# Expert weights split into high and low parts during the head phases and kept in DRAM, seven row buffers

### What does this kernel compute?

```python
x = x + attn(layernorm(x))        # 32 heads of 128; silu(qkv), blockwise decayed state, RMS norm, sigmoid gate, out_w
def ffn(x, W_gate, b_gate, W_e, b_e):
    logits = x @ W_gate + b_gate
    _, top_idx = jax.lax.top_k(logits, 2)
    y_all = relu(einsum('bsd,edh->bseh', x, W_e) + b_e)
    return take_along_axis(y_all, top_idx[..., None], axis=2).mean(axis=2)
x = x + ffn(layernorm(x), ...)
```

### What was edited?

In each of the 32 head phases one quarter of an expert's matrix (128 x 512) is loaded, its high part made on ScalarE, its low part on GpSimd, and both are stored to DRAM. After the heads all high parts (8 MB) and low parts (8 MB) are loaded whole: the high parts as `we` was, five experts' low parts once the last gate is applied, three more and the biases after the last output tile. The expert tiles index these with a register on TensorE; `expert_hi`, `expert_lo` and `rest_lo` are gone. The row buffers go from 4 to 7. Several small tensors are moved. The diff, cut to its core:

```diff
+AHEAD = 7
...
+        piece = sb("piece", [P, HID])
+        piece_hi = sb("piece_hi", [P, HID], F32R)
+        piece_lo = over("piece_lo", [P, HID], at_piece, F32R)
...
-        we = over("we", [P, EXPERTS, HC * HID], early)
+        weh, wel = (over(n, [P, EXPERTS, HC * HID], at, F32R) for n, at in (("weh", early), ("wel", at_lo)))
-        rows = [over(f"rows{j}", [P, ROW], at_rows + 4 * (HID + 8) * j) for j in range(4)]
-        weh = [over(f"weh{j}", [P, HC, HID], at, F32R) for j, at in enumerate((at_hi0, at_hi1, at_x))]
+        rows = [over(f"rows{j}", [P, ROW], at_rows + 4 * (HID + 8) * j) for j in range(AHEAD)]
...
@@ sync, phase @@
+                    need(sp, piece_sent, g.times(32))
+                    sp.dma_start(piece[:, :], experts[g.times(1)]).then_inc(piece_in, 16)
...
+                    sp.wait_ge(piece_hi_ready, g.times(1, 1))
+                    sp.dma_start(pieces_at[0][g.times(1)], piece_hi[:, :].bitcast(F32)).then_inc(piece_sent, 16)
+                    sp.wait_ge(piece_lo_ready, g.times(1, 1))
+                    sp.dma_start(pieces_at[1][g.times(1)], piece_lo[:, :].bitcast(F32)).then_inc(piece_sent, 16)
@@ sync, after the phases @@
+            sp.wait_ge(piece_sent, 32 * HEADS)
             for e in range(EXPERTS):
-                sp.dma_start(we[:, e, :], experts[e]).then_inc(we_in, 16)
+                sp.dma_start(*whole(weh, 0, e)).then_inc(weh_in, 16)
             sp.wait_ge(s_done, TILES * HEADS)
             sp.wait_ge(o_done, 2 * HEADS)
             sp.wait_ge(gt_ready, 2 * HEADS)
-            sp.dma_start(be[:, :, :].rearrange("p e h -> p (e h)"),
-                         b_exp.broadcast_to([P, EXPERTS * HID])).then_inc(be_in, 16)
+            sp.wait_ge(w_lo[1], HC * (WLAST - 1) + 1)
+            for e in range(LATE):
+                sp.dma_start(*whole(wel, 1, e)).then_inc(wel_in, 16)
             for t in range(TILES):
                 sp.wait_ge(x2_ready, t + 1)
                 sp.dma_start(out[t * P:(t + 1) * P, :], xs[:, t, :]).then_inc(out_sent, 16)
+            sp.wait_ge(y_done, PAIRED + TILES)
+            for e in range(LATE, EXPERTS):
+                sp.dma_start(*whole(wel, 1, e)).then_inc(wel_in, 16)
+            sp.dma_start(be[:, :, :].rearrange("p e h -> p (e h)"),
+                         b_exp.broadcast_to([P, EXPERTS * HID])).then_inc(be_in, 16)
...
-                if n >= 4:
-                    sp.wait_ge(f_added[(n - 4) % 3], 16 * landed(n - 4))
-                sp.dma_start(rows[n % 4][:, :], slots_at[at]).then_inc(rows_in[n % 4], 16)
+                if n >= AHEAD:
+                    sp.wait_ge(f_added[(n - AHEAD) % 3], 16 * landed(n - AHEAD))
+                sp.dma_start(rows[n % AHEAD][:, :], slots_at[at]).then_inc(rows_in[n % AHEAD], 16)
@@ gpsimd, phase @@
+                if project:
+                    pool.wait_ge(piece_hi_ready, g.times(1, 1))
+                    nc.gpsimd.tensor_tensor(piece_lo[:, :], piece[:, :], piece_hi[:, :].bitcast(F32),
+                                            ALU.subtract).then_inc(piece_lo_ready, 1)
...
             for n in range(SLOT_TILES):
-                if n >= 1:
-                    add_rows(n - 1)
-                if n + 2 < SLOT_TILES:
-                    rest_lo(n + 2)
-            add_rows(SLOT_TILES - 1)
+                add_rows(n)
@@ scalar, phase @@
+                    if project and s == 5:
+                        act.wait_ge(piece_in, g.times(16, 16))
+                        nc.scalar.activation(piece_hi[:, :], piece[:, :], ACT.Copy).then_inc(piece_hi_ready, 1)
@@ scalar and vector, expert tiles @@
-            expert_hi(0)
-            expert_hi(1)
...
-                if n + 2 < SLOT_TILES:
-                    expert_hi(n + 2)
...
-                if n + 2 < SLOT_TILES:
-                    held.append(expert_lo(n + 2))
@@ tensor, expert_tile @@
+                e = nc.tensor.value_load(slot_expert[0:1, n:n + 1], min_val=0, max_val=EXPERTS - 1)
                 if n == 0:
...
+                    pe.wait_ge(weh_in, 16 * EXPERTS)
+                    pe.wait_ge(wel_in, 16 * EXPERTS)
...
                 for c in range(HC):
-                    if c in (0, 2):
-                        pe.wait_ge(wel_ready, 2 * n + 1 + c // 2)
-                    if c == HC - 1:
-                        pe.wait_ge(wel_rest, n + 1)
+                    cols = slice(c * HID, (c + 1) * HID)
                     last = three(ps_out[n % 4][:, :], (gxh[n % 2][:, c, :], gxl[n % 2][:, c, :]),
-                                 (weh[n % 3][:, c, :], wel[n % 3][:, c, :]), c == 0, c == HC - 1)
+                                 (weh[:, e, cols], wel[:, e, cols]), c == 0, c == HC - 1)
```

More of the change, by code:

```diff
@@ L106, in layer @@
         kT0 = sb("kT0", [P, TOKENS])
-        at_split = here()
         gT0, qdT0 = (sb(n, [P, TOKENS]) for n in ("gT0", "qdT0"))
-        at_bias = here()
         qT1, kT1, gT1, qdT1 = (sb(n, [P, TOKENS]) for n in ("qT1", "kT1", "gT1", "qdT1"))
-        at_rows = here()
         raw1 = sb("raw1", [P, HC, WCOLS])
-        at_hi1 = here()
         wh1 = sb("wh1", [P, HC, WCOLS], F32R)
-        at_lo1 = here()
         wl1 = sb("wl1", [P, HC, WCOLS], F32R)
-        at_hi0 = here()
         gh = [sb(f"gh{j}", [P, TOKENS], F32R) for j in range(2)]
-        at_lo0 = here()
         gl = [sb(f"gl{j}", [P, TOKENS], F32R) for j in range(2)]
-        at_turned = here()
         v = sb("v", [P, TILES, 2 * HD])
@@ L126, in layer @@
         xs = sb("xs", [P, TILES, HID])
+        at_rows = here()
         yacc = sb("yacc", [P, TILES, ROW])
@@ L132, in layer @@
         sq = [sb(f"sq{j}", [P, HALF]) for j in range(2)]
+        at_gt = here()
         gt = [sb(f"gt{j}", [P, HALF]) for j in range(2)]
@@ L147, in layer @@
         blank = sb("blank", [P, ROW])
+        at_piece = here()
+        piece = sb("piece", [P, HID])
+        piece_hi = sb("piece_hi", [P, HID], F32R)
+        piece_lo = over("piece_lo", [P, HID], at_piece, F32R)
         wg = sb("wg", [P, HC, EXPERTS])
@@ L155, in layer @@
         lg = sb("lg", [P, 2, EXPERTS])
-        more = sb("more", [P, 2, EXPERTS, EXPERTS])
-        same = sb("same", [P, 2, EXPERTS, EXPERTS])
+        more, same = (over(n, [P, 2, EXPERTS, EXPERTS], at_gt + 4 * HALF + 8 * k * EXPERTS * EXPERTS)
+                      for k, n in enumerate(("more", "same")))
         rank = sb("rank", [P, 2, EXPERTS])
@@ L164, in layer @@
         ends = sb("ends", [P, EXPERTS])
-        past = sb("past", [P, SLOT_TILES, EXPERTS])
+        past = over("past", [P, SLOT_TILES, EXPERTS], at_gt)
         which = sb("which", [P, SLOT_TILES])
@@ L172, in layer @@
         after = [sb(f"after{j}", [P, SLOT_TILES], I32) for j in range(2)]
-        we = over("we", [P, EXPERTS, HC * HID], early)
-        gxh, gxl = ([over(f"{n}{j}", [P, HC, P], at_split + (2 * j + k) * 4 * HC * P, F32R) for j in range(2)]
-                    for k, n in enumerate(("gxh", "gxl")))
-        be = over("be", [P, EXPERTS, HID], at_bias)
-        rows = [over(f"rows{j}", [P, ROW], at_rows + 4 * (HID + 8) * j) for j in range(4)]
-        weh = [over(f"weh{j}", [P, HC, HID], at, F32R) for j, at in enumerate((at_hi0, at_hi1, at_x))]
-        wel = [over(f"wel{j}", [P, HC, HID], at, F32R)
-               for j, at in enumerate((at_lo0, at_lo1, at_x + 4 * HC * HID))]
-        xT = [over(f"xT{j}", [P, HC, P], at_turned + 4 * HC * P * j) for j in range(2)]
+        at_lo = early + 4 * EXPERTS * HC * HID
+        at_bias = at_lo + 4 * EXPERTS * HC * HID
+        weh, wel = (over(n, [P, EXPERTS, HC * HID], at, F32R) for n, at in (("weh", early), ("wel", at_lo)))
+        be = over("be", [P, EXPERTS, HID], at_bias)
+        xT = [over(f"xT{j}", [P, HC, P], at_bias + 4 * EXPERTS * HID + 4 * HC * P * j) for j in range(2)]
+        gxh, gxl = ([over(f"{n}{j}", [P, HC, P], at_x + (2 * j + k) * 4 * HC * P, F32R) for j in range(2)]
+                    for k, n in enumerate(("gxh", "gxl")))
+        rows = [over(f"rows{j}", [P, ROW], at_rows + 4 * (HID + 8) * j) for j in range(AHEAD)]
         z = gt
@@ L195, in layer @@
         slots_at = nc.dram_tensor("slots_at", (DUMMY + 1, P, ROW), F32).ap()
+        pieces_at = [nc.dram_tensor(n, (HEADS, P, HID), F32).ap() for n in ("pieces_hi", "pieces_lo")]
         slot_rows = slots_at.rearrange("n p c -> (n p) c")
@@ L205, in layer @@
         blanked = sem("blanked")
-        we_in = sem("we_in")
+        piece_in = sem("piece_in")
+        piece_hi_ready = sem("piece_hi_ready")
+        piece_lo_ready = sem("piece_lo_ready")
+        piece_sent = sem("piece_sent")
+        weh_in = sem("weh_in")
+        wel_in = sem("wel_in")
         be_in = sem("be_in")
@@ L253, in layer @@
         plan_ready = sem("plan_ready")
-        rows_in = [sem(f"rows_in{j}") for j in range(4)]
+        rows_in = [sem(f"rows_in{j}") for j in range(AHEAD)]
         gt_turned = sem("gt_turned")
@@ L257, in layer @@
         gxl_ready = sem("gxl_ready")
-        weh_ready = sem("weh_ready")
```

(51 more changed lines are left out.)

### What did one profiled run look like?

The page is one execution under the profiler, slowest core; times in us unless marked ns, Lnnn a source line. Parts: engine busy times, 40 slices in busy tenths (PEclk is TensorE's granted clock), DMA queues, the critical chain, the costliest instruction groups (busy, mean ns, idle before and its releaser), DMA issues.

```text
span 1352.3 us, 21753 instructions
## 1 busy us (share of the span) xinstructions
PE 1260.8 (93%) x7356; PEld 1094.3 (81%) x7356; DVE 557.2 (41%) x1124; ACT 490.3 (36%) x968; POOL 281.8 (21%) x216
## 2 busy tenths in 40 slices
PE   5999999999999999999999999999999999846773
PEld 4888888888888989898988888888888887635553
DVE  6233333333434243424333333333333334766773
ACT  3343333333333333333333333333333333435552
POOL 3211111111111111111111111111111111244553
PEclk9999999999999999999999999999999999958887
DMA  6111121111111111111111111111111114644553
GB/s 215 56 60 60 59 59 58 58 57 48 45 43 44 54 58 58 58 58 58 58 58 58 58 58 58 58 58 58 58 58 57 39 48 156 256 157 79 95 97 59
DMA packets 30943, 97.84 MB, mean 72 GB/s; under 512 B 3840, under 2 KB 8064, under 8 KB 25408
## 3 DMA queue, kind: packets, MB, share of 16 engines
q1 hardware_dynamic: 26208, 86.94, 20.2%
q0 software_dynamic: 4704, 10.52, 4.5%
HBM read 67.66 MB, written 29.79 MB: 72 GB/s over the span
## 4 chain that ended last, share of the span: by engine, by line
PE 86%; DVE 5%; DMA 4%; issue 2%; ACT 1%; SPq 0%; POOL 0%; POOLq 0%; DVEq 0%; ACTq 0%
PE ps_proj L963 14%; PE ps_proj L965 14%; PE ps_proj L964 13%; PE ps_vo L963 9%; PE ps_vo L965 9%; PE ps_vo L964 9%; PE ps_o L1032 4%; PE ps_s L990 4%; PE ps_o L1037 4%; PE ps_kv L1027 4%; PE ps_t L988 2%; DMA out<-sq,rows 2%; DVE wel L901 1%; DMA out<-relu,rows 1%; DMA rows<-slots_at 1%
## 5 line engine op out<-in xcount | busy, mean ns | idle before, releaser
L963 PE MATMUL ps_proj<-xl,wh 128*128 128x512 f32 x768 | 324.5, 423 | 1.9 <-DVE xl L703 1.9
L965 PE MATMUL ps_proj<-xh,wl 128*128 128x512 f32 x768 | 302.9, 394 | 0.0
L964 PE MATMUL ps_proj<-xh,wh 128*128 128x512 f32 x768 | 300.6, 391 | 0.0
L512 ACT ACTIVATE kn<-ps_t,cst 128x128 f32<-128x128 f32 x254 | 93.2, 367 | 517.9 <-PE ps_t L988 511.2
L745 DVE TENSOR_TENSOR pm<-ps_s,cst 128x128 f32<-128x128 f32 x254 | 74.0, 291 | 372.6 <-PE ps_s L990 372.1
L388 POOL TENSOR_TENSOR sqacc<-sqacc,sq 128x512 f32<-128x512 f32 x64 | 82.8, 1294 | 538.0 <-ACT sq L497 538.0
L400 POOL TENSOR_TENSOR qdT<-qT,cst 128x512 f32<-128x512 f32 x64 | 97.8, 1528 | 402.4 <-ACT qT L544 213.9
L965 PEld LDWEIGHTS ps_proj<-xh,wl 128*128 128x128 f32 x768 | 144.6, 188 | 33.7
L963 PEld LDWEIGHTS ps_proj<-xl,wh 128*128 128x128 f32 x768 | 145.7, 190 | 24.0 <-DVE xl L703 2.8
L964 PEld LDWEIGHTS ps_proj<-xh,wh 128*128 128x128 f32 x768 | 146.0, 190 | 22.7
L763 DVE SCALAR_TENSOR_TENSOR kv<-kv,cst,ps_kv 128x128 f32<-128x128 f32 x192 | 66.7, 347 | 222.7 <-PE ps_kv L1027 221.0
(11 more groups left out here) (177 smaller groups left out, 2009.7 us busy)
## 6 DMA issues: line engine op xcount, KB each, us to landing
raw<-weights SPq DMA_DIRECT2D x34, 1280.0 KB, 6.8
slots_at<-blank SPq DMA_DIRECT2D x65, 258.0 KB, 7.2
we<-experts SPq DMA_DIRECT2D x8, 1024.0 KB, 13.1
rows<-slots_at SPq DMA_DIRECT2D x23, 258.0 KB, 2.7
cst<-head_consts SPq DMA_DIRECT2D x32, 129.5 KB, 2.1
xs<-x SPq DMA_DIRECT2D x8, 256.0 KB, 6.9
be<-b_exp SPq DMA_DIRECT2D x1, 2048.0 KB, 10.4
out<-xs SPq DMA_DIRECT2D x8, 256.0 KB
```

The costliest lines, as they stand in the source:

```text
L512: nc.scalar.activation(kn[:, :], pst[:, 0:HD], ACT.Copy, scale=cst[prev][:, KD:KD + 1]).then_inc(kn_ready, 1)
L963: nc.tensor.matmul(ps, stat[0], mov[1], start=first, stop=False)
L964: nc.tensor.matmul(ps, stat[0], mov[0], start=False, stop=False)
L965: return nc.tensor.matmul(ps, stat[1], mov[0], start=False, stop=last)
```

### How fast was the old version?

| what | value |
| --- | --- |
| median of three runs | 1354.71 us |
| profiled execution: time, span | 1354.06 us, 1352.3 us |
| TensorE busy, share of the span | 1260.8 us, 93% |
| VectorE, ScalarE, GpSimd busy | 557.2, 490.3, 281.8 us |
| loads of `rows`, issue to landing, median | 2.7 us |
| adds into `out`, issue to landing, median | 4.8 us |
| first and last issue of an add into `out` | 1218.1 us, 1343.3 us |
| indirect stores of routed rows, issued | 1179.5 to 1201.7 us |
| expert weights in the trace, `we<-experts` | 8 loads of 1024 KB |

### What was expected?

It took TensorE to bound the head phases and a loop over four row buffers the expert tiles. 30 us less between adds, against 3 us of loads, 2 us of pieces and 2 us of register read and clocks, gave 1332 us, range 1315 to 1350.

### Did it help?

The kernel now needs 2.3% less time.

The changed kernel takes 1322.52 us (median of 4 runs, 1321.57 to 1323.82) against 1355.03 us before (4 runs): a ratio of 0.9766, 95% interval 0.9754 to 0.9778, 32 us less. The profiled execution took 1322.88 us, with a span of 1321.1 us.

What follows compares the result with a forecast made beforehand.

Steps and rivals of the forecast that it cites:

- The sum: Whole kernel: 30 us less between first and last add, against 3, 2 and 2 us of costs; 23 us less.
- one loop, the one over the row buffers: Expert tiles: an add lands before its row buffer reloads; some 21.6 us for four tiles, behind TensorE's 45.1 us wait.
- seven row buffers and the missing weight splits: Expert tiles: together they take the row-buffer loop away; only the order of the adds stays.
- about two tiles: Row-buffer loop: time from loading a row buffer to its own add, beside 4.8 us landing and 2.7 us load.
- The sum from adds and tiles: First to last add into out: waiting intervals plus TensorE-paced ones give 95 us in place of 125 us.
- 10 intervals of 5.47 us: Adds into out: seven changes of expert and three unused tiles wait for the add before, 5.47 us each.
- 12 of 3.3 us: Adds into out: the other 12 intervals follow TensorE at about 3.3 us a tile.
- The start: After the last output tile: 5 MB of low parts and biases load beside the routing stores; 3 us later start allowed.
- The head phases: Head phases: ScalarE's copy and GpSimd's subtraction fall in idle time of both; 2 us allowed in all.
- The rival: Expert tiles: 0.62 clock (over 5 us a tile) or 2 us register-read stalls; about 1362 us; chance of slower 0.07.

### Why was the prediction right in the outcome and where its account failed?

The prediction was 1332 us, range 1315 to 1350 us, faster with 0.90; measured were 1322.5 us. The direction was right and the gain came to 32 us where 23 us were forecast. The account behind it named one of two causes, and the change happened to remove both; in this the outcome was partly luck. The sum came near partly because its errors run against each other, as told below.

**Main cause.** In the kernel before, two rings, loops in which each piece of work waits for the one before it, each held an expert tile at about 5.4 to 5.5 us, while TensorE's own work on it takes 3.2 us. One ran through the four row buffers; the other through the splitting of the expert's matrix for every tile (bias add on VectorE, relu and high part on ScalarE, low parts on VectorE). The change takes both away, the first by seven row buffers and the second by reading the weights already split, and the stretch from the first to the last add into `out` shrinks from 125.3 to 87.7 us. With seven row buffers alone the kernel took 1353.5 us (124.8 us for that stretch, its chain of waits going round the split ring in 5.47 us); with the weights split beforehand but four row buffers it took 1355.8 us (119.4 us, and a start 6 us later). So the gain is neither that of the buffers nor that of the splits: each hid the other.

**The step that failed.** The prediction named one loop, the one over the row buffers, and let "seven row buffers and the missing weight splits" take it away together. By that account seven row buffers alone should have won most of it; they won nothing. The split ring stood in the trace of before and wasn't read: VectorE's bias adds (`gt`) at 1263.11, 1268.58 and 1274.05 us are 5.47 us apart, and before the low parts (`wel`) between each pair VectorE waits.

```profile
1263.11 0.68 DVE L920 TENSOR_TENSOR gt<-ps_vo,be 128x512 f32<-128x512 f32 x1
...
1265.74 2.91 DVE L901 TENSOR_TENSOR wel<-we,weh 128x1024 fp32r<-128x1024 f32 x2 [1.35 <-ACT weh L612]
1268.58 0.68 DVE L920 TENSOR_TENSOR gt<-ps_proj,be 128x512 f32<-128x512 f32 x1
...
1271.21 2.91 DVE L901 TENSOR_TENSOR wel<-we,weh 128x1024 fp32r<-128x1024 f32 x2 [1.36 <-PE ps_proj L965]
1274.05 0.68 DVE L920 TENSOR_TENSOR gt<-ps_proj,be 128x512 f32<-128x512 f32 x1
```

The profile puts the second of these waits down to TensorE, but the high part that it must wait for, begun on ScalarE at 1269.94 us, is 1.07 us long and ended only at 1271.01 us; all the other waits of this kind from 1220 us on are put down to ScalarE.

The loop over the row buffers was also traced wrongly. Of the 45.1 us for which TensorE waits for rows, and which the prediction laid to this loop, 11.6 us are the wait for the first rows, outside of it. The prediction added up 4.8 us of landing, 2.7 us of loading and "about two tiles" to 21.6 us for four tiles, where two tiles of 5.47 us give 18.4 us. With the weights split beforehand and four row buffers, the trace shows two adds in 10.1 us, by way of ScalarE's order, in which the high part of a later tile's rows stands ahead of an earlier tile's relu. The period came out nearly alike.

**The sum from adds and tiles.** For the time from the first to the last add the prediction took 10 intervals of 5.47 us between adds that wait for each other and 12 of 3.3 us, which it gave as 95 us (the terms come to 94.3 us). Of the 22 intervals after, 10 are 5.4 us or longer and sum to 60.6 us, 6.1 us each, and the other 12 sum to 27.1 us, 2.3 us each: 87.7 us. The number of waiting adds was right. The short intervals were mis-sized: while one add waits, TensorE goes on, so the next adds find their results ready and follow each other at GpSimd's pace. Ten of the twelve are 1.9 to 2.4 us; only two, at 3.2 us, are at TensorE's pace. This gained 12.5 us more than forecast. The waiting ones are dearer than before (6.1 in place of 5.47 us), which took 5.9 us back; often a second add has been issued only about 2 us ahead of the wait, which I take for the reason, though no run tests it.

**The start.** The prediction allowed 3 us for the loads that now stand beside the stores of routed rows; the first add starts 6.4 us later. From 1184 to 1209 us the DMA engines' busy share is 1.03, against 0.54 in the like stretch of before. These windows are of the kernel after, then of the kernel before (columns: stretch, its us, busy of five engines, clock, DMA share, GB/s).

```profile
1184.00:1209.00 25.00, 7.03 (x67) 6.73 (x66) 12.13 (x56) 2.92 (x5) 12.14 (x13) 0.54 1.03 369
```

```profile
1184.00:1204.00 20.00, 6.52 (x62) 6.30 (x62) 12.48 (x57) 5.12 (x8) 12.13 (x13) 0.51 0.54 201
```

The last routing store is issued at 1202.22 us in place of 1201.68 us, but the first row load, which waits for the stores to land, starts at 1212.21 us in place of 1205.51 us. From the last store to that load are 10.0 us in place of 3.8 us; with the 2 MB of the biases loaded behind the first rows they were 5.3 us. So the biases' load is most of it; that the rest is the three late low parts is not tested. The two queues, q1 with the loads and q0 with the indirect stores, share the engines while this goes on; in the DMA view of the kernel after, 1180 to 1202 us, both take a large part:

```profile
q1 hardware_dynamic: 1850, 3.78, 53.5%
q0 software_dynamic: 953, 3.16, 38.5%
```

The Trainium skill, "DMA: Bandwidth & Descriptors", section "Queues, rings and completion order", says that each DMA engine goes round the queues it has work for, one packet at a time. The trace agrees so far as it goes: q0 moves on with 38.5% beside q1's 53.5%, neither stopped by the loads nor ahead of them, and its stores land later. The single turns aren't seen in it.

**The head phases.** The prediction allowed 2 us for one copy on ScalarE, one subtraction on GpSimd and three transfers of 256 KB in each of the 32 phases. They cost nothing that can be seen: the sums of squares for the RMS norm start on TensorE at 1152.43 us after and at 1153.49 us before.

**The rival.** The prediction's strongest way to a loss, at 1362 us, was that TensorE stays at 0.62 of full clock in the tiles or that the register read of every tile stalls it by 2 us. Neither came. From 1218 to 1308 us the granted clock is 0.96 of the full 2.4 GHz after, against 0.87 before, and 0.85 in the run with four row buffers, where TensorE still waits; ahead of that, from 1206 to 1218 us, it is 0.50 after, where TensorE has stood idle, and 0.62 before. From one tile's transposes to the next are 3.18 us, with the register read in them.

### What carries over to other kernels?

When all engines of a stretch are partly idle and the stretch keeps one even period, look for every ring with that period, not for the first: write down for each buffer that is used again, and for each pair of engines that feed each other, how long once round takes. Rings of nearly the same period hide each other, so a test of one remedy alone can show nothing although the remedy is needed: here each half alone gave a ratio of 0.9999 and 1.0016, both together 0.9766. And a load that is moved ahead of a deadline can delay whatever else must land before that deadline, as the 2 MB of biases here put off the first row load by 4.7 us; what isn't needed for the first tile can go behind the first tile's own loads.

### What did the runs show of the hardware that was not expected?

Where two-input instructions of VectorE and GpSimd overlap, one of the two gets longer in the rows below. In the head phases VectorE's low part of 128 x 640 weights takes 0.82 us, but 1.51 us where GpSimd's new subtraction is under way as it starts. Where VectorE's was first, at 517.28 us, it kept its 0.82 us and GpSimd's product `qdT` took 1.78 us, against 1.29 us for the same shape at 509.89 us, where none of these subtractions of VectorE runs. From the timelines of the kernel after:

```profile
517.28 0.82 DVE L702 TENSOR_TENSOR wl<-raw,wh 128x640 fp32r<-128x640 f32 x1
526.30 1.51 DVE L702 TENSOR_TENSOR wl<-raw,wh 128x640 fp32r<-128x640 f32 x1
```

```profile
517.46 1.78 POOL L419 TENSOR_TENSOR qdT<-qT,cst 128x512 f32<-128x512 f32 x1 [6.28 <-ACT qT L552]
...
525.84 1.28 POOL L428 TENSOR_TENSOR piece_lo<-piece,piece_hi 128x512 fp32r<-128x512 f32 x1 [4.34 <-ACT piece_hi L555]
```

The mean of these 128 subtractions rose from 818 to 957 ns; TensorE didn't wait for them, so it cost nothing here. In the expert tiles of before the same thing seems to lie in the split ring. By shape, from 1140 us on (count, busy us, mean ns, idle before), VectorE's low part of half the size takes longer than the full one, and GpSimd's own low part runs at that time:

```profile
L901 DVE TENSOR_TENSOR wel<-we,weh 128x512 fp32r<-128x512 f32 x23 | 41.4, 1799 | 0.0
L436 POOL TENSOR_TENSOR wel<-we,weh 128x512 fp32r<-128x512 f32 x23 | 34.4, 1494 | 10.5 <-ACT weh L612 10.5
L901 DVE TENSOR_TENSOR wel<-we,weh 128x1024 fp32r<-128x1024 f32 x23 | 29.2, 1271 | 31.1 <-ACT weh L612 29.7 <-PE ps_proj L965 1.4
```

The mean of the half-size ones is 1799 ns and the shortest of VectorE's low parts took 679 ns, so about 1.1 us of each turn of that ring may have been this, an estimate; no run took it away alone. The Trainium skill, "SBUF — State Buffer", section "Who interferes with whom", says that a VectorE instruction with two inputs in SBUF contends with a GpSimd instruction that reads SBUF. The rows agree: 1.51 us lies between VectorE's own 0.82 us and the 1.64 us that it would take if it waited for all that is left of GpSimd's 1.28 us (0.82 us after the 0.46 us already past) and then did its own 0.82 us.
